# Masked attention with exact splits: the zero products ahead of each chunk's weighted sums

## Chip, cores and metric

The kernel runs on one core of one Trainium2 chip. The metric is the device time of one execution in microseconds; a comparison takes medians over several executions on the same chip.

## What is computed

A graph-attention layer followed by a mixture of experts, on x (4096 x 128) and adj (4096 x 4096, integers 0 or 1, about 0.2% ones). Cut to what matters:

```python
xn = layernorm(x)
Qn, Kn = unit_rows(xn @ Wq.T), unit_rows(xn @ Wk.T)
att = softmax(where(adj > 0, Kn @ Qn.T, -9e15), axis=1)
prop = att @ xn                        # a row without an edge keeps xn
x = x + 0.5 * prop + 0.5 * xn
xf = layernorm(x)                      # 4096 x 128
gate = top-2 softmax of xf @ Wg + bg + bias, over 8 experts
x = x + sum_e gate[:, e] * (relu(xf @ W1[e] + b1[e]) @ W2[e] + b2[e])
```

## The kernel before, in words

**Precision.** Every float32 operand of a product is split into a float16 high part and a bfloat16 low part, and a product is three matmuls: high by high, high by low, low by high.

**Tiling.** The 4096 rows are 8 chunks (c = 0 to 7) of 512 rows (SUB = 4 tiles of 128). For each chunk the 4096 columns are 16 steps (p = 0 to 15) of 256 columns (two halves of 128), so the main loop has 128 steps, n = 16 c + p. The program is written out instruction by instruction for each engine in its own block (the blocks begin at L382 for SyncE, L445 for GpSimd, L559 for ScalarE, L707 for TensorE, L1008 for VectorE), and the engines meet at semaphores only. Nothing orders the work but these lists and their waits.

**One step.** VectorE's convert (L1024) turns adjacency integers into a mask, four steps ahead. TensorE's scores(n + 2) (L715) adds the mask (four 128-column matmuls, L728) and three 512-column matmuls (L731, L732, L733) in each of two PSUM banks. ScalarE's exps(n + 2) (L601) takes the exponential of both (L610) and the float16 high part (L612). VectorE's low(n + 2) (L1095, L1101) forms the low part. TensorE's attend(n) (L782) multiplies them with the rows of xn: for each of two halves and each of the four tiles s of the chunk, three matmuls (L789, L791, L793), 24 in a step.

**The weighted sums.** ps_o holds, for the four tiles s of the chunk, 128 sums and, from a column of constants in xa, the denominator (129 columns of 256). Tiles 0 and 1 lie in one PSUM bank, tiles 2 and 3 in another. All 16 x 24 products of a chunk accumulate there (start=False). Before the first of them, at p = 0, TensorE waits until VectorE has read the sums of the chunk before (semaphore o_free, L935) and calls clear() (L906): two matmuls with one row of zeros as weights (zero1, 1 x 128) against 512 zeros, with start=True, one for each bank. VectorE's finish(c) (L1136), at p = 15, waits for the last attend of the chunk, forms the reciprocals (L1140 to L1143) and adds the scaled sums to base (L1147, four instructions, the last signals o_free).

**What hangs on a chunk's end.** During the next chunk's steps: residual at p = 0 (L1151), second_stats at p = 1 (L1161; its L1169 signals l2_st), a power on GpSimd (second_rstd, L496, L499), normalise at p = 3 (L1171; its drain L1179 signals l2_x), transposes on TensorE at p = 4 (L888, L892; TURN_X), the high part on ScalarE (L645) and the low part on VectorE at p = 5 (L1185), gate products at p = 6, ranking at p = 7, weights at p = 9. After chunks 1, 3, 5 and 6 a group of chunks is complete: count at p = 10 (L873), route_rows and route_slots on VectorE at p = 11 and 12 (L1238 to L1268; L1267 writes the slots, the drain behind it signals rows_ok), and GpSimd's scatter (L515): two indirect DMAs for each 128 rows, 16 for a group of two chunks (L523). GpSimd works in order: second_rstd(c), split_rows(c), gather of an older group, scatter; so second_rstd of chunk 2 stands behind the scatter of group 0, and that of chunk 4 and chunk 6 behind those of groups 1 and 2.

**Expert tiles.** From c = 3, p = 5 on, most steps carry one sorted tile of a finished group (two in chunk 7): hidden(m) (L813) on TensorE between scores and attend, its ReLU on ScalarE (L629), the splits on VectorE (L1108, L1110), project(m) (L826) a step later. In the steps at p = 0 of chunks 4 and 6 a tile is there, in those of chunks 5 and 7 none. Steps after n = 127 finish the last tiles, with keep_busy matmuls into ps_o; then the last chunk is done densely, expert by expert.

Of the kernel before, what the change touches and what calls it, by code (L numbers as in the profile page):

```python
# [13 lines left out]
P = 128  # L14
SUB = 4
# [12 lines left out]
def gnn_moe_layer(nc, x, adj, Wq, Wk, Wg, bg, bias, W1, b1, W2, b2, out):  # L28
    N, D = x.shape
# [5 lines left out]
    S = N // SW  # L35
# [34 lines left out]
    def group_of(c):  # L70

        return next(g for g, cs in enumerate(GROUPS) if c in cs)

    def ends_group(c):

        return c < LAST and GROUPS[group_of(c)][-1] == c
# [3 lines left out]
    for g in range(len(GROUPS)):  # L80
# [4 lines left out]
        while left:  # L85
            c, p = divmod(n0, S)
# [14 lines left out]
    def tiles(n):  # L101

        return at_step.get(n, [])
# [9 lines left out]
    def projected(n):  # L113

        return [m for m in range(M_T) if STEP_OF[m] + (1 if STEP_OF[m] < C * S - 1 else LAG) == n]
# [9 lines left out]
    with ExitStack() as ctx:  # L125
        def sb(name, shape, dt):
            return ctx.enter_context(nc.sbuf_tensor(name, shape, dt))

        def ps(name, shape, dt):
            return ctx.enter_context(nc.psum_tensor(name, shape, dt))  # L130

        def sem(name):
            return ctx.enter_context(nc.semaphore(name))
# [4 lines left out]
        xa = sb("xa", [P, T, D + 1], F16)  # L138
# [6 lines left out]
        e_h = sb("e_h", [P, ER, PAIR * CH], F16)  # L145
# [20 lines left out]
        zero1 = sb("zero1", [1, 2 * D], F16)  # L166
# [67 lines left out]
        ps_o = ps("ps_o", [P, SUB, 2 * P], F32)  # L234
# [59 lines left out]
        o_free = sem("o_free")  # L294
# [45 lines left out]
        def tile(m, t):  # L340

            return m[:, bass.ds(t, 1), :].rearrange("p a d -> p (a d)")
# [364 lines left out]
        def _(pe):  # L707
            M = nc.tensor
# [6 lines left out]
            def scores(n, u):  # L715

                pe.wait_ge(conv, n + 1)
                p = n & (S - 1)
                ch = bass.ds(((n >> (S.bit_length() - 1)) & (C - 1)) * CH, CH)
                for b in range(PAIR):  # L720
                    v = PAIR * n + b
                    if v >= 3:
                        pe.wait_ge(e_ok, v - 2)
                    o = ps_s[:, v % 3, :]
                    j = bass.ds(p * SW + b * P, P)

                    for s in range(SUB):
                        M.matmul(o[:, s * P:(s + 1) * P],  # L728
                                 noedge[:, bass.ds(n & (RING - 1), 1), s, b * P:(b + 1) * P].rearrange("p a j -> p (a j)"),
                                 mask_i[:], start=(s == 0), stop=False, skip_group_check=True)  # L730
                    M.matmul(o, kqh[:, 1, j], kqh[:, 0, ch], start=False, stop=False, skip_group_check=True)  # L731
                    M.matmul(o, kqh[:, 1, j], kql[:, 0, ch], start=False, stop=False, skip_group_check=True)  # L732
                    M.matmul(o, kql[:, 1, j], kqh[:, 0, ch], start=False, stop=True,  # L733
                             skip_group_check=True).then_inc(s_ps, 1)
# [47 lines left out]
            def attend(n, p, u):  # L782

                pe.wait_ge(el_ok, n + 1)
                for b in range(PAIR):
                    j = p * PAIR + b
                    for s in range(SUB):
                        w = slice(b * CH + s * P, b * CH + (s + 1) * P)
                        M.matmul(ps_o[:, s, 0:D + 1], e_h[:, u, w], tile(xa, j), start=False, stop=False,  # L789
                                 skip_group_check=True)  # L790
                        M.matmul(ps_o[:, s, 0:D], e_h[:, u, w], tile(xl, j), start=False, stop=False,  # L791
                                 skip_group_check=True)
                        mm = M.matmul(ps_o[:, s, 0:D + 1], e_l[:, u, w], tile(xa, j), start=False, stop=True,  # L793
                                      skip_group_check=True)
                mm.then_inc(pv, 1)
# [92 lines left out]
            def transposes(c):  # L888

                pe.wait_ge(l2_x, c + 1)  # L890
                for s in range(SUB):
                    mm = M.transpose(ps_z[:, s * P:(s + 1) * P], xc[:, 0, s, :], ident[:])  # L892
                mm.then_inc(t_ps, 1)
# [9 lines left out]
                    mm = M.matmul(o, x2l[:, i], wgh[:], start=False, stop=True)  # L903
                mm.then_inc(g_ps, 1)

            def clear():  # L906

                for s in range(0, SUB, 2):
                    M.matmul(ps_o[:, s:s + 2, :], zero1[:, 0:P], zero1[:].unsqueeze(1).broadcast_to([1, 2, 2 * D]),
                             start=True, stop=True, skip_group_check=True)  # L910

            def keep_busy():

                for _ in range(2):
                    M.matmul(ps_o[:, 2:4, :].rearrange("p s d -> p (s d)"), ident_h[:], kqh[:, 1, 0:CH], start=True, stop=True,
                             skip_group_check=True)
# [7 lines left out]
            for n in range(C * S):  # L924
                c, p = divmod(n, S)
                u = p % 2
                if n + 2 == S - CH // SW:
                    pe.wait_ge(kth_ok, C)
                    pe.wait_ge(ktl_ok, C)
                if n < C * S - 2:  # L930
                    scores(n + 2, u)
                before_n = sum(len(tiles(i)) for i in range(n))
                if p == 0:
                    if c > 0:
                        pe.wait_ge(o_free, c)  # L935
                    clear()
                if c > 0 and p == TURN_X:
                    pe.wait_ge(h_ok, before_n)
                    transposes(c - 1)
                elif c > 0 and p == GATE:  # L940
                    pe.wait_ge(h_ok, before_n)
                    gate(c - 1)
                elif c > 0 and p == COUNT and ends_group(c - 1):
                    pe.wait_ge(h_ok, before_n)
                    count(group_of(c - 1))
                if tiles(n):
                    if p == TURN_X + 1:
                        pe.wait_ge(t_l, c)
                    elif p == GATE + 1:
                        pe.wait_ge(g_rd, c)  # L950
                    elif p == COUNT + 1 and ends_group(c - 1):
                        pe.wait_ge(c_rd, group_of(c - 1) + 1)
                for m in tiles(n):
                    load_owner(m)
                for i, m in enumerate(tiles(n)):
                    pe.wait_ge(h_ok, m - i)
                    hidden(m, z_of(m))
                if n == 2 * S:
                    pe.wait_ge(b2_moved, 48)
                    pe.wait_ge(wff_h, PIECES)  # L960
                    pe.wait_ge(w_l, 1 + PIECES)
                attend(n, p, n % ER)
                for m in projected(n):
                    project(m, owners[m])
                for m in turned_at(n):
                    turn_rows(m)
# [462 lines left out]
```

## Time and profile before

| | |
|---|---|
| median of 3 runs | 645.62 us (644.55, 645.62, 646.15) |
| the profiled execution, its own time | 647.09 us |
| its span, first to last instruction | 645.3 us |
| mean granted TensorE clock in it | 0.976 |
| TensorE matmul busy | 572.8 us, 89% of the span |
| VectorE busy | 492.4 us, 76% |
| ScalarE busy | 432.1 us, 67% |
| GpSimd busy | 203.2 us, 31% |
| main loop (n = 0 to 127) | from about 74 to 564 us |

The profiled execution is one of many, 1.47 us above the median of the others; times inside it are read from the start of the span. Matmuls are pipelined: a row's length contains the way through the array, so what a matmul costs in a stream is the distance from its start to the next start, not its length. A bracket at the end of a row says how long the engine had been idle before it, and what released it.

### The profile page before, as it was taken

The numbers are of one execution on the slowest core, as the hardware profiler recorded it, in microseconds if no ns is written. First come the engines' busy times: TensorE is split into PE (matmuls) and PEld (weight loads), VectorE is DVE, ScalarE is ACT, GpSimd is POOL, SyncE is SP. The second block draws the span as 40 slices with busy tenths as digits, with TensorE's granted clock in tenths as the row PEclk, the third lists the DMA queues.
The fourth block names the chain that finished last, engine by engine and source line by source line (L and its number), as shares of the span: only waits on it lengthen the run. The fifth ranks groups of instructions, "written<-read, shape, count | busy, mean of one in ns | idle before, by whom it ended". The sixth has DMA issues, their size and how long they took to land.

```text
span 645.3 us, 18534 instructions
## 1 busy us (share of the span) xinstructions
PE 572.8 (89%) x6773; PEld 436.6 (68%) x6871; DVE 492.4 (76%) x1133; ACT 432.1 (67%) x745; POOL 203.2 (31%) x186
## 2 busy tenths in 40 slices
PE   2565799999999987999999999999999998978884
PEld 2344577777777766777777777777777776756553
DVE  6989577787697866768777878787778787676487
ACT  2567788677767764777677667777766775645473
POOL 4777000020020482001103864211037643405450
PEclk9679899999999998999999999999999998989999
DMA  9700666873553444444444655544446522223331
GB/s 255 275 1 2 196 191 218 284 238 134 197 196 132 152 172 169 148 165 149 165 160 152 205 188 174 181 149 165 160 149 209 184 57 73 64 67 92 103 92 50
DMA packets 64648, 98.64 MB, mean 153 GB/s; under 512 B 4120, under 2 KB 45872, under 8 KB 64560
## 3 DMA queue, kind: packets, MB, share of 16 engines
q1 hardware_dynamic: 58592, 87.83, 40.2%
q0 software_dynamic: 3584, 7.35, 3.9%
q10 hardware_dynamic: 2384, 2.26, 1.3%
q8 instruction: 59, 0.97, 0.6%
q14 instruction: 29, 0.24, 0.1%
HBM read 80.63 MB, written 16.78 MB: 151 GB/s over the span
## 4 chain that ended last, share of the span: by engine, by line
PE 67%; issue 10%; DVE 9%; DVEq 5%; POOL 4%; ACT 3%; DMA 1%; ACTq 0%
PE ps_s L733 9%; PE ps_o L789 8%; PE ps_o L793 8%; PE ps_o L791 7%; PE ps_s L728 7%; PE ps_s L731 7%; PE ps_s L732 4%; POOL xs_rows L523 3%; PE ps_y L838 2%; PE ps_y L833 2%; PE ps_z L821 2%; PE ps_y L839 1%; PE ps_y L840 1%; PE ps_t L804 1%; DVE base L1321 1%
## 5 line engine op out<-in xcount | busy, mean ns | idle before, releaser
L610 ACT ACTIVATE e_f<-ps_s 128x512 f32<-128x512 f32 x256 | 152.5, 597 | 104.2 <-PE ps_s L733 103.2
L1101 DVE TENSOR_TENSOR e_l<-e_f,e_h 128x1024 bf16<-128x1024 f32 x128 | 159.5, 1246 | 79.9 <-ACT e_h L612 76.3
L793 PE MATMUL ps_o<-xa,e_l 128*128 128x129 f16 x1024 | 182.6, 222 | 0.0
L789 PE MATMUL ps_o<-xa,e_h 128*128 128x129 f16 x1024 | 182.5, 222 | 0.0
L791 PE MATMUL ps_o<-xl,e_h 128*128 128x128 bf16 x1024 | 182.3, 220 | 0.0
L612 ACT ACTIVATE e_h<-e_f 128x1024 f16<-128x1024 f32 x128 | 135.3, 1057 | 4.1
L789 PEld LDWEIGHTS ps_o<-xa,e_h 128*128 128x128 f16 x1024 | 100.7, 98 | 8.3 <-issue 2.5
L791 PEld LDWEIGHTS ps_o<-xl,e_h 128*128 128x128 f16 x1024 | 101.1, 99 | 5.9
L728 PE MATMUL ps_s<-mask_i,noedge 128*128 128x128 bf16 x1024 | 99.5, 220 | 3.1 <-ACT kqh L586 2.4
L733 PE MATMUL ps_s<-kqh,kql 128*128 128x512 f16 x256 | 97.7, 382 | 5.1 <-issue 0.2
L793 PEld LDWEIGHTS ps_o<-xa,e_l 128*128 128x128 bf16 x1024 | 100.7, 98 | 0.0
L523 POOL DMA_INDIRECT xs_rows<-w_in,idx x56 | 62.8, 1122 | 117.9 <-issue 117.9
L731 PE MATMUL ps_s<-kqh 128*128 128x512 f16 x256 | 97.5, 381 | 0.0
L728 PEld LDWEIGHTS ps_s<-mask_i,noedge 128*128 128x128 bf16 x1024 | 73.7, 98 | 34.5 <-ACT kqh L586 2.6
L1026 DVE TENSOR_SCALAR noedge<-adj_in 128x1024 bf16<-128x1024 int32 x128 | 95.4, 746 | 1.3
L499 POOL TENSOR_TENSOR rstd<-veps,half 128x4 f32<-128x4 f32 x8 | 14.8, 1849 | 203.4 <-DVE veps L1169 203.4
L732 PE MATMUL ps_s<-kql,kqh 128*128 128x512 bf16 x162 | 61.8, 381 | 0.0
L619 ACT ACTIVATE w_in<-ps_t 128x256 f16<-128x256 f16 x84 | 31.1, 383 | 31.7 <-PE ps_t L804 30.6
L540 POOL DMA_INDIRECT xt_yg<-ys_rows,idx x32 | 38.6, 1208 | 27.1 <-DVEq L1132 18.8
L733 PEld LDWEIGHTS ps_s<-kqh,kql 128*128 128x128 bf16 x256 | 25.2, 98 | 30.5 <-issue 0.6
L629 ACT ACTIVATE w_in<-ps_z,b1c 128x128 f32<-128x128 f32 x128 | 39.2, 357 | 7.8 <-PE ps_z L823 6.1
L1110 DVE TENSOR_TENSOR w_in<-w_in 128x256 bf16<-128x256 f32 x84 | 35.7, 425 | 6.3
(211 smaller groups left out, 1040.9 us busy)
## 6 DMA issues: line engine op xcount, KB each, us to landing
adj_in<-in_adj_dram SPq DMA_DIRECT2D x32, 2048.0 KB, 8.7
xs_rows<-xs SPq DMA_DIRECT2D x18, 256.0 KB, 8.9
xs<-xs_rows SPq DMA_DIRECT2D x18, 256.0 KB, 2.9
ys_rows<-w_in SPq DMA_DIRECT2D x18, 256.0 KB, 2.5
base<-in_x_dram SPq DMA_DIRECT2D x4, 512.0 KB, 7.1
out_dram<-base SPq DMA_DIRECT2D x8, 256.0 KB
w_in<-in_L_ffn_W_dram ACTq DMA_DIRECT2D x1, 1024.0 KB, 9.5
xs_rows<-w_in,idx POOLq DMA_INDIRECT x56
```

The lines of the kernel that those rows point to most:

```text
L523: nc.gpsimd.indirect_dma_start(out=xs_d[g], out_offset=bass.IndirectOffsetOnAxis(ap=idx[:, k, t:t + 1], axis=0), in_=x2r[:, i // SUB, i % ...
L610: A.activation(e_f[:, n % 2, b * CH:(b + 1) * CH], ps_s[:, v % 3, :], ACT.Exp, scale=SC).then_inc(e_ok, 1)
L612: A.activation(e_h[:, u], e_f[:, n % 2], ACT.Copy).then_inc(eh_ok, 1)
L728: M.matmul(o[:, s * P:(s + 1) * P], noedge[:, bass.ds(n & (RING - 1), 1), s, b * P:(b + 1) * P].rearrange("p a j -> p (a j)"), mask_i[:], ...
L731: M.matmul(o, kqh[:, 1, j], kqh[:, 0, ch], start=False, stop=False, skip_group_check=True)
L732: M.matmul(o, kqh[:, 1, j], kql[:, 0, ch], start=False, stop=False, skip_group_check=True)
L733: M.matmul(o, kql[:, 1, j], kqh[:, 0, ch], start=False, stop=True, skip_group_check=True).then_inc(s_ps, 1)
L789: M.matmul(ps_o[:, s, 0:D + 1], e_h[:, u, w], tile(xa, j), start=False, stop=False, skip_group_check=True)
L791: M.matmul(ps_o[:, s, 0:D], e_h[:, u, w], tile(xl, j), start=False, stop=False, skip_group_check=True)
L793: mm = M.matmul(ps_o[:, s, 0:D + 1], e_l[:, u, w], tile(xa, j), start=False, stop=True, skip_group_check=True)
L1026: V.tensor_scalar(noedge[:, bass.ds(n & (RING - 1), 1)].rearrange("p a s j -> p (a s) j"), adj_in[:, b, :, q * SW:(q + 1) * SW], 0, None, ...
L1101: V.tensor_tensor(e_l[:, u], e_f[:, n % 2], e_h[:, u], ALU.subtract).then_inc(el_ok, 1)
```

## The change

The function clear() and its two calls' worth of zero products go. In the first step of a chunk the wait for o_free moves into attend, behind the wait for the low parts, and so behind hidden(m) where the step has a tile. The first product of the chunk in each of the two banks (j = 0, tiles 0 and 2, the high-by-high one) carries start=True; all others stay as they are. zero1 is still set in memory.

```diff
             def attend(n, p, u):
 
                 pe.wait_ge(el_ok, n + 1)
+                if p == 0 and n > 0:
+                    pe.wait_ge(o_free, n // S)
                 for b in range(PAIR):
                     j = p * PAIR + b
                     for s in range(SUB):
                         w = slice(b * CH + s * P, b * CH + (s + 1) * P)
-                        M.matmul(ps_o[:, s, 0:D + 1], e_h[:, u, w], tile(xa, j), start=False, stop=False,
+                        M.matmul(ps_o[:, s, 0:D + 1], e_h[:, u, w], tile(xa, j),
+                                 start=(j == 0 and s % 2 == 0), stop=False,
                                  skip_group_check=True)
...
-            def clear():
-
-                for s in range(0, SUB, 2):
-                    M.matmul(ps_o[:, s:s + 2, :], zero1[:, 0:P], zero1[:].unsqueeze(1).broadcast_to([1, 2, 2 * D]),
-                             start=True, stop=True, skip_group_check=True)
-
...
                 before_n = sum(len(tiles(i)) for i in range(n))
-                if p == 0:
-                    if c > 0:
-                        pe.wait_ge(o_free, c)
-                    clear()
                 if c > 0 and p == TURN_X:
```

## Rows read from the trace of the kernel before

**Rows 1.** The page: lines of the chain that ended last, with their shares of the span.
```profile
PE ps_s L733 9%; PE ps_o L789 8%; PE ps_o L793 8%; PE ps_o L791 7%; PE ps_s L728 7%; PE ps_s L731 7%; PE ps_s L732 4%; POOL xs_rows L523 3%; PE ps_y L838 2%; PE ps_y L833 2%; PE ps_z L821 2%; PE ps_y L839 1%; PE ps_y L840 1%; PE ps_t L804 1%; DVE base L1321 1%
```

**Rows 2.** Line L909, the clears: count, length min/median/max; idle before them (us, times).
```profile
L909 PE MATMUL ps_o<-zero x16: 374/379/385, 74.3 to 492.2; 1*128 1x512 f16 x16
...
  issue: 2.1, 5
  DVE base L1147: 1.6, 3
```

**Rows 3.** Timeline of TensorE, step n = 1: start us, length us, engine line operation.
```profile
77.32 0.38 PE L731 MATMUL ps_s<-kqh 128*128 128x512 f16 x1
...
77.75 0.38 PE L733 MATMUL ps_s<-kqh,kql 128*128 128x512 f16 x1
77.97 0.22 PE L789 MATMUL ps_o<-xa,e_h 128*128 128x129 f16 x1
```

**Rows 4.** Timeline of TensorE at the start of chunk 5, the clears between the rows.
```profile
361.79 0.38 PE L733 MATMUL ps_s<-kqh,kql 128*128 128x512 f16 x1
...
362.63 0.23 PE L789 MATMUL ps_o<-xa,e_h 128*128 128x129 f16 x1
```

**Rows 5.** Timeline of VectorE and TensorE at the start of chunk 1.
```profile
123.54 1.13 DVE L1147 SCALAR_TENSOR_TENSOR base<-ps_o,den,base 128x128 f32<-128x128 f32 x4
...
124.72 0.60 PE L909 MATMUL ps_o<-zero 1*128 1x512 f16 x2
125.25 0.23 PE L789 MATMUL ps_o<-xa,e_h 128*128 128x129 f16 x1
```

**Rows 6.** Who waited for whom on TensorE: us in total, times, longest.
```profile
PE ps_z L821 <- issue: 6.0, 6, 2.4
```

**Rows 7.** Timeline, chunks 2 and 3: VectorE, GpSimd, then TensorE, up to L892.
```profile
216.51 0.17 DVE L1267 CAST idx<-slot_f 128x16 int32<-128x16 f32 x1
...
236.05 1.23 DVE L1101 TENSOR_TENSOR e_l<-e_f,e_h 128x1024 bf16<-128x1024 f32 x1 [0.36 <-ACT e_h L612]
237.19 0.69 DVE L1026 TENSOR_SCALAR noedge<-adj_in 128x1024 bf16<-128x1024 int32 x1
...
217.58 1.60 POOL L523 DMA_INDIRECT xs_rows<-w_in,idx  x1 [27.41 <-issue]
...
236.23 1.88 POOL L523 DMA_INDIRECT xs_rows<-w_in,idx  x1 [0.30 <-issue]
...
241.91 1.06 POOL L499 TENSOR_TENSOR rstd<-veps,half 128x4 f32<-128x4 f32 x1
...
237.23 0.22 PE L789 MATMUL ps_o<-xa,e_h 128*128 128x129 f16 x1
...
244.29 0.63 PE L892 MATMUL ps_z<-ident,xc 128*128 128x128 f32 x4 [3.80 <-DVEq L1179]
```

**Rows 8.** Timeline, chunks 4 and 5: VectorE's slots, GpSimd's scatter and the power behind.
```profile
346.28 0.18 DVE L1267 CAST idx<-slot_f 128x16 int32<-128x16 f32 x1
...
347.24 1.05 POOL L523 DMA_INDIRECT xs_rows<-w_in,idx  x1 [34.28 <-issue]
...
368.14 0.96 POOL L523 DMA_INDIRECT xs_rows<-w_in,idx  x1 [0.30 <-issue]
369.28 1.98 POOL L499 TENSOR_TENSOR rstd<-veps,half 128x4 f32<-128x4 f32 x1 [0.18 <-DVE veps L1169]
```

**Rows 9.** Timeline of VectorE, then TensorE, in chunk 5, up to the transposes.
```profile
371.37 1.23 DVE L1101 TENSOR_TENSOR e_l<-e_f,e_h 128x1024 bf16<-128x1024 f32 x1 [0.41 <-ACT e_h L612]
...
373.12 1.11 DVE L1177 TENSOR_SCALAR xc<-base,mv,rstd 128x128 f32<-128x128 f32 x4
374.47 1.60 DVE L1101 TENSOR_TENSOR e_l<-e_f,e_h 128x1024 bf16<-128x1024 f32 x1 [0.25 <-ACT e_h L612]
...
375.66 0.27 PE L892 MATMUL ps_z<-ident,xc 128*128 128x128 f32 x1
```

**Rows 10.** Busy time behind the wait of L892: stretch, length, PE, PEld, DVE, ACT, POOL, clock, DMA.
```profile
245.30:248.70 3.40, 3.18 (x26) 2.62 (x25) 3.40 (x4) 0.64 (x2) 1.69 (x1) 0.50 1.03 390
```

## The prediction

> **What bounds the kernel now.** I read the page's chain first: the lines that head it are those of scores and attend, and the TensorE lines named there sum to 59% of the span [rows 1]. So in the main loop TensorE hands its own next instruction on. The view of who waited for whom says the same from the other side: its long waits there are few, six in front of L821 with 2.4 us as the longest [rows 6] and one of 3.80 in front of L892 in chunk 3 [rows 7]. A microsecond of TensorE's stream is therefore worth a microsecond, unless one of these waits swallows it.
>
> **What a clear costs.** A matmul's row is longer than its place in the stream, so I take distances between starts. In an ordinary step L731 starts 0.43 us before L733, two 512-column matmuls, and L733 0.22 before the first L789 of attend [rows 3]. At the start of chunk 5 the same distance from L733 to L789 is 362.63 - 361.79 = 0.84 us, with the two clears between them [rows 4]. The clears cost 0.84 - 0.22 = 0.62 us: 0.43 for twice 512 columns and 0.19 around them, where the array goes from 128 rows of weights to one row and back. Five clears are of this kind, those of chunks 0, 4, 5, 6 and 7: the view of line L909 has five whose idle time nothing released and three that waited for VectorE's L1147 [rows 2].
>
> The Trainium skill (TensorE: Matmul & The Clock Gate, section Back-to-back issue gap) puts a sustained 512-column matmul at about 131 ns; an estimate by that page has 0.26 us for a pair and about 2.2 us for the whole change. Two of them take 0.43 in the dense stream of rows 3: the trace disagrees.
>
> **Where o_free is waited for** (chunks 1, 2, 3) the wait stays: VectorE's four L1147 end at 123.54 + 1.13 = 124.67, the clear starts at 124.72, and the first L789 at 125.25 [rows 5]. Without the clears L789 starts where the clear did, and 0.53 us go. In the other chunks TensorE reaches the wait when it did before (or later by hidden(m), in chunks 4 and 6), and there it has long been met. Before chunk 0 there is none. The other wait now ahead of it, for the low part, comes first in the program already and is met at every chunk's start. The flag itself I cost at nothing: the first of each four L728 carries it already, and no wait or gap stands in front of these or behind them.
>
> **What is late next.** A clear that goes brings TensorE's stream forward by 0.5 to 0.6 us against everything that was started before. Four things follow the end of a chunk.
>
> (1) The low parts. VectorE is furthest behind at p = 3. In chunk 3 it was done with low(n) before it began to wait for the next, at 236.05 - 0.36 = 235.69, and TensorE starts attend(n) at 237.23 [rows 7]: at least 1.5 us of room, which covers 0.62.
>
> (2) Normalise and the transposes. VectorE is behind after finish, residual and statistics, and has caught up when it waits for ScalarE, 0.41 us at p = 2 and 0.25 at p = 4 [rows 9]; together 0.66, just over 0.62, so it follows TensorE in full by L1185 at p = 5, on which the expert tiles wait. The transposes have room of their own: normalise ends at 374.23, L892 starts at 375.66 without a wait [rows 9]. The waits of L821 on such chains [rows 6] begin at a TensorE instruction and move with it.
>
> (3) The power behind scatters 1 and 2. In chunk 5 GpSimd is free 0.18 us before VectorE's statistics arrive [rows 8]; with these 0.62 earlier the scatter holds the power and it loses about 0.45. But it ends at 371.26, 1.86 us before its reader at 373.12 [rows 8, 9]: covered. Chunk 7 is alike.
>
> (4) The power behind scatter 0. Here nothing covers it. The slots are written at 216.5, the 16 indirect DMAs run from 217.58 to 241.9, the power to 242.97, normalise follows, and L892 starts at 244.29 after 3.80 us of idle TensorE [rows 7]. This scatter starts ten microseconds ahead of chunk 3's clear and does not move with it. The clear of chunk 3 makes TensorE wait 0.53 longer and gains nothing in itself. The clears of chunks 0 to 2 do count, as VectorE's slots come in step with TensorE.
>
> **A term that comes back.** Scatter 0 takes 24.3 us, the 16 of scatter 1 take 347.24 to 369.10, 21.9 [rows 7, 8]. A DMA with no convert near its end takes 0.96 [rows 8]; the longest, 236.23 + 1.88 = 238.11, ends 0.23 after the convert that ran from 237.19 to 237.88 [rows 7]. This convert follows a low part that waited 0.36 us for ScalarE [rows 7], hence for TensorE. With TensorE 0.53 earlier that wait goes, the convert ends 0.36 earlier, the DMA with it, and the power, normalise and L892 follow. So chunk 3 gives 0.36 by this road. The bounds are 0 and, if this DMA escaped the convert altogether, 1.88 - 0.96 = 0.92; I take 0.36, since the DMA wants to end at 237.19, when the convert (then 236.83 to 237.52) still runs.
>
> The Trainium skill (SBUF — State Buffer, section Who interferes with whom) has it that VectorE and GpSimd share a port pair under an exclusive lock; by that rule, the trace agrees.
>
> **Sum.** Chunk 0: 0.62. Chunks 1 and 2: 2 x 0.53 = 1.06. Chunk 3: 0.36. Chunks 4 to 7: 4 x 0.62 = 2.48. Together 4.52 us. Against the profiled execution's own time, 647.09 - 4.5 = 642.6; against the median, 645.62 - 4.52 = 641.1. The two differ by 1.47, about what one stretch at the lower clock costs (C below). About 0.3%, 1.9 us, is what a measurement of this kernel can tell from no change.
>
> **Rivals.**
> *A. A clear is worth less than the starts show.* Only the streamed columns return (0.43 a pair; the 0.19 around them turn up elsewhere, as a later weight load): 7 x 0.43 + 0.36 = 3.4 us, 642.2. Against it: the step without a clear has no such gap [rows 3]. Chance 0.08. The Trainium skill (TensorEngine Tiling (Array Packing), section Key Properties) says that a change of tiling mode drains the array; by that rule, the 0.19 go with the clears. Or the two matmuls overlap and half of their streaming is all that returns: 7 x 0.22 + 0.36 = 1.9 us, 643.7, near what the page on the clock gate would give; the dense starts of rows 3 speak against it. Chance 0.02.
>
> *B. More is swallowed.* If scatter 0 were started by something that TensorE does not pace, chunks 0 to 2 would be lost to the wait of 3.80 as well: 4.5 - 1.7 = 2.8 us, 642.8. For it: the release is not named. Against: from L1267 to the first indirect DMA are 1.07 us here and 0.96 at scatter 1 [rows 7, 8], the same link. Or the 2.4 us in front of L821 [rows 6], in chunk 7, hold all of chunks 4 to 7: 2.0 us, 643.6. Against: VectorE's work ahead of it waits again and again for ScalarE. Together 0.12.
>
> *C. The clock.* After the wait of 3.80 us TensorE ran at half the granted clock (1.2 instead of 2.4 GHz) for 3.4 us [rows 10] and lost 1.7. That wait becomes a little longer, the others shift. One more such stretch leaves 2.8 us of gain, 642.8, chance 0.09; one fewer gives 6.2, 639.4, chance 0.06.
>
> *D. Slower: scatter 0 falls worse between the converts.* Its place is GpSimd from 217.6 to 241.9, ahead of L892, where every microsecond counts in full. Without the 0.36 the change brings 4.16 us, so it decides from where the scatter grows by 4.2, to 28.5 us. If all 16 took the longest length seen, 16 x 1.88 + 15 x 0.30 = 34.6 [rows 7], that is 10.3 more, and 645.62 + 10.3 - 4.2 = 651.8. Against: the first half of it keeps its place against VectorE, a step has one convert and room for two DMAs of 0.96 + 0.30, and scatter 1, in other phases, is shorter, not longer. Chance 0.03.
>
> *E. The flag does not begin the bank for its second tile.* Then the sums would be wrong, not the time; it leaves the forecast as it is.
>
> **Numbers.** The forecast's own case holds 0.60. Its uncertainty, some 0.7 us for the term of chunk 3, the room of 0.66 against 0.62 and the spread of medians, gives 640.1 to 642.1. With A, B and one more stretch of clock the range goes up to 643.4, with one fewer down to 639.4. Faster by over 0.3% (below 643.7): 0.86. Same: 0.11, from the worse ends of A, B and C, singly or together. Slower by over 0.3%: 0.03, D.
>
> **What would show it.** In the changed profile: no L909; L733 and the first product of a chunk 0.22 us apart in chunks 0, 5 and 7, and in chunks 1 to 3 the first product 0.05 behind the end of L1147; the wait in front of L892 in chunk 3 at 3.80 + 0.53 - 0.36, about 4.0 us; the first indirect DMA of scatter 0 at 217.58 - 1.68 = 215.9, of scatter 1 at 347.24 - 1.68 - 0.36 - 0.62 = 344.6; and about 4.5 us less at the end. I am wrong if the scatters start where they did, if a new wait for e_l (L1101) appears in the first steps of a chunk, or if a stretch at half clock is there that was not.

## The result, and the profile after

The changed kernel has a median of 641.75 us (6 runs, 641.0 to 643.3), the kernel before one of 645.75 in the same comparison (6 runs, 644.55 to 646.54). The ratio is 0.9937, with a 95% interval of 0.9923 to 0.9952: 3.1 to 5.0 us faster, 4.1 in the middle. Forecast were 641.1 and a gain of 4.52.

The profiled execution took 642.14 us, its span is 640.4 (before 645.3), the mean granted clock 0.981 (before 0.976). Its page has the same picture, with TensorE's matmuls at 568.2 us where they were 572.8, and again L733 and behind it the three lines of attend (8% each) at the head of the chain. No L909 is left:

```profile
PE 568.2 (89%) x6757; PEld 437.0 (68%) x6855; DVE 491.7 (77%) x1133; ACT 431.6 (67%) x745; POOL 202.8 (32%) x186
...
PE 68%; issue 10%; DVE 9%; DVEq 4%; POOL 4%; ACT 3%; DMA 1%; ACTq 0%
```

Line numbers have moved. The three products of attend are L791, L794 and L796, low is L1094, the convert L1019, finish L1140, statistics L1162, the drain behind normalise L1172, the transposes L895, hidden L824.

**The spans hold something that is not the change.** The timeline of TensorE in the changed kernel has the scores just ahead of the first attend here, the columns as in [rows 3]:

```profile
71.99 0.40 PE L728 MATMUL ps_s<-mask_i,noedge 128*128 128x128 bf16 x4 [0.73 <-ACT e_f L610]
```

Before, the row of the same instruction starts at 73.35. The 1.36 us arise ahead of everything that the diff touches, and over all profiled executions of this document the L733 ahead of the first product starts anywhere between 72.1 and 74.6. So I compare stretches inside the loop, not the two spans.

**The starts of chunks.** The timeline of TensorE in the changed kernel, at chunk 0, at chunk 1 with VectorE's finish ahead of it, and at chunk 5 (answers to [rows 4, 5]):

```profile
72.65 0.38 PE L733 MATMUL ps_s<-kqh,kql 128*128 128x512 f16 x1
72.87 0.22 PE L791 MATMUL ps_o<-xa,e_h 128*128 128x129 f16 x1
...
121.53 1.13 DVE L1140 SCALAR_TENSOR_TENSOR base<-ps_o,den,base 128x128 f32<-128x128 f32 x4
122.31 0.38 PE L733 MATMUL ps_s<-kqh,kql 128*128 128x512 f16 x1
122.81 0.22 PE L791 MATMUL ps_o<-xa,e_h 128*128 128x129 f16 x1
...
357.80 0.38 PE L733 MATMUL ps_s<-kqh,kql 128*128 128x512 f16 x1
358.01 0.22 PE L791 MATMUL ps_o<-xa,e_h 128*128 128x129 f16 x1
```

From L733 to the first product are now 0.22 us in chunks 0 and 5, the distance of an ordinary step. In chunk 1 it is 0.50, as TensorE still waits for finish. L1140 ends at 122.66, and the product starts 0.15 behind it, not 0.05. In all eight chunks, in us (a tile's products lie between the two in chunks 4 and 6):

| chunk | 0 | 1 | 2 | 3 | 4 | 5 | 6 | 7 |
|---|---|---|---|---|---|---|---|---|
| L733 to first product, before | 0.85 | 0.94 | 0.94 | 0.94 | 1.19 | 0.84 | 1.19 | 0.85 |
| after | 0.22 | 0.50 | 0.50 | 0.50 | 0.55 | 0.21 | 0.56 | 0.21 |
| gone | 0.63 | 0.44 | 0.44 | 0.44 | 0.64 | 0.63 | 0.63 | 0.64 |
| forecast | 0.62 | 0.53 | 0.53 | 0.36, by the scatter | 0.62 | 0.62 | 0.62 | 0.62 |

The row "gone" sums to 4.49 us. The forecast's 4.52 is not a sum over the same things: at the starts it wants 4.69 (5 x 0.62 and 3 x 0.53), of which chunk 3's 0.53 is swallowed and 0.36 comes back by the scatter.

**Chunk 3.** The timeline of VectorE, then GpSimd, then TensorE, in the changed kernel (answers to [rows 7]):

```profile
230.95 1.23 DVE L1094 TENSOR_TENSOR e_l<-e_f,e_h 128x1024 bf16<-128x1024 f32 x1
232.09 0.69 DVE L1019 TENSOR_SCALAR noedge<-adj_in 128x1024 bf16<-128x1024 int32 x1
232.69 1.22 DVE L1094 TENSOR_TENSOR e_l<-e_f,e_h 128x1024 bf16<-128x1024 f32 x1
233.83 0.69 DVE L1019 TENSOR_SCALAR noedge<-adj_in 128x1024 bf16<-128x1024 int32 x1
...
214.67 1.59 POOL L523 DMA_INDIRECT xs_rows<-w_in,idx  x1 [27.41 <-issue]
...
233.31 1.43 POOL L523 DMA_INDIRECT xs_rows<-w_in,idx  x1 [0.30 <-issue]
235.05 0.95 POOL L523 DMA_INDIRECT xs_rows<-w_in,idx  x1 [0.30 <-issue]
...
238.56 1.05 POOL L499 TENSOR_TENSOR rstd<-veps,half 128x4 f32<-128x4 f32 x1
...
240.93 1.09 PE L895 MATMUL ps_z<-ident,xc 128*128 128x128 f32 x4 [3.80 <-DVEq L1172]
```

The wait of 0.36 us ahead of the low part is gone, and the DMA of 1.88 us has become one of 1.43. In both kernels it ends 0.23 or 0.22 us behind its convert: here 233.31 + 1.43 against 233.83 + 0.69. The wait ahead of the transposes is 3.80 us, what it was. From the first product of chunk 2 to L895 are 67.45 us, before 67.91 (176.38 to 244.29): 0.46 less. Of this, 0.45 is the DMA that ends sooner. The 0.44 that went at chunk 3's own start is no part of it: it made TensorE begin its wait sooner, and the wait stayed 3.80 since its end came sooner by as much.

**The account.** From loop start to loop end (the L733 ahead of the first product to the start of the last attend) before has 488.96 us and after 485.01: 3.95 less. Up to the first product of chunk 7 they are 418.52 and 414.08, 4.44 less. Counted as the forecast counts, with the 0.46 by the scatter in place of chunk 3's own 0.44, the terms sum to 4.51. What is missing in 3.95 is given back in chunk 7: from its first to its last attend it is 70.44 us before and 70.93 after. In either kernel a stretch at half the granted clock lies in it, and it stands at other instructions. The timeline of TensorE and the busy time by windows in the changed kernel, at its wait of 2.40 us ahead of L824 and behind it:

```profile
536.11 0.23 PE L824 MATMUL ps_z<-w_in,w1h 128*128 128x128 f16 x1 [2.40 <-issue]
...
536.10:537.50 1.40, 1.28 (x17) 1.00 (x18) 0.59 (x1) 0.00 (x0) 0.00 (x0) 1.00 0.17 47
537.60:541.00 3.40, 3.40 (x30) 3.11 (x29) 2.28 (x9) 1.84 (x6) 0.00 (x0) 0.51 0.00 0
```

The columns are those of [rows 10]: TensorE ran 1.4 us at 1.00 after the wait, then 3.4 us at 0.51. None of the kernels of experiments 2 to 12 has a clear in chunk 7. With one such stretch in it their chunk 7 takes 70.44 to 70.93 us (2, 4, 8, 9 and 12), with none 69.17 to 69.44 (3, 5, 6, 7 and 10), with two 72.20 (11). So a stretch costs 1.0 to 1.8 us there, and 0.49 is no more than its place makes from one execution to the next; it needs no clear to explain it. Span against span: 1.36 ahead of the loop, 3.95 in it, and the part behind it 0.36 longer, 4.95 together.

### The profile page after: what moved, and what is told of

The parts are those of the page before. It is cut to its first block, busy times and chain, and to the rows that moved or that the text cites. A ratio compares the mean times of both kernels' runs of the same rounds, so it can differ in the third digit from the quotient of the medians.

```text
span 640.4 us, 18508 instructions
## 1 busy us (share of the span) xinstructions
PE 568.2 (89%) x6757; PEld 437.0 (68%) x6855; DVE 491.7 (77%) x1133; ACT 431.6 (67%) x745; POOL 202.8 (32%) x186
## 3 DMA queue, kind: packets, MB, share of 16 engines
q10 hardware_dynamic: 2384, 2.26, 1.3%
## 4 chain that ended last, share of the span: by engine, by line
PE 68%; issue 10%; DVE 9%; DVEq 4%; POOL 4%; ACT 3%; DMA 1%; ACTq 0%
PE ps_s L733 9%; PE ps_o L791 8%; PE ps_o L796 8%; PE ps_o L794 8%; PE ps_s L728 7%; PE ps_s L731 7%; PE ps_s L732 4%; POOL xs_rows L523 3%; PE ps_y L841 2%; PE ps_y L836 2%; PE ps_z L824 2%; PE ps_y L842 1%; PE ps_t L807 1%; PE ps_y L843 1%; PE ps_z L826 1%
## 5 line engine op out<-in xcount | busy, mean ns | idle before, releaser
L1094 DVE TENSOR_TENSOR e_l<-e_f,e_h 128x1024 bf16<-128x1024 f32 x128 | 159.5, 1246 | 76.2 <-ACT e_h L612 71.8
L791 PE MATMUL ps_o<-xa,e_h 128*128 128x129 f16 x1024 | 182.5, 222 | 0.4
L796 PE MATMUL ps_o<-xa,e_l 128*128 128x129 f16 x1024 | 182.7, 222 | 0.0
L794 PE MATMUL ps_o<-xl,e_h 128*128 128x128 bf16 x1024 | 182.4, 220 | 0.0
L791 PEld LDWEIGHTS ps_o<-xa,e_h 128*128 128x128 f16 x1024 | 100.7, 98 | 7.9 <-issue 1.7
L794 PEld LDWEIGHTS ps_o<-xl,e_h 128*128 128x128 f16 x1024 | 101.2, 99 | 6.3
L733 PE MATMUL ps_s<-kqh,kql 128*128 128x512 f16 x256 | 97.5, 381 | 5.0
L796 PEld LDWEIGHTS ps_o<-xa,e_l 128*128 128x128 bf16 x1024 | 100.7, 98 | 0.0
L1019 DVE TENSOR_SCALAR noedge<-adj_in 128x1024 bf16<-128x1024 int32 x128 | 95.2, 744 | 1.3
L733 PEld LDWEIGHTS ps_s<-kqh,kql 128*128 128x128 bf16 x256 | 25.1, 98 | 30.5 <-issue 0.6
```

The lines of the kernel that those rows point to most:

```text
L1019: V.tensor_scalar(noedge[:, bass.ds(n & (RING - 1), 1)].rearrange("p a s j -> p (a s) j"), adj_in[:, b, :, q * SW:(q + 1) * SW], 0, None, ...
L1094: V.tensor_tensor(e_l[:, u], e_f[:, n % 2], e_h[:, u], ALU.subtract).then_inc(el_ok, 1)
```

## The experiments

The theory: a clear costs what the starts show, 0.43 us of columns and 0.19 around them where the array changes between 128 rows and one. In chunk 3 the clear is swallowed by the wait for a scatter that was started earlier, and only its effect on one DMA comes through. In chunks 4 to 7 nothing swallows it. The rivals are A (only the columns return), B (the waits ahead of hidden swallow chunks 4 to 7) and C (the clock). Each group of four kernels shares its runs of the kernel before: median 646.55 us for the first, 645.33 for the second, 646.34 for the third. Ratios are to these.

**1. The zeros with 128 rows** (edit of the kernel before; 128 rows of zeros in memory where there was one, as many columns streamed).

```diff
-        zero1 = sb("zero1", [1, 2 * D], F16)
+        zero1 = sb("zero1", [P, 2 * D], F16)
...
-                    ... zero1[:].unsqueeze(1).broadcast_to([1, 2, 2 * D]),
+                    ... zero1[:].unsqueeze(1).broadcast_to([P, 2, 2 * D]),
```

> The kernel before, with its clears in place, but zero1 has 128 rows instead of one, so the array needs no other tiling for them. My theory: the 0.19 us around a pair of clears are the change from 128 rows of weights to one and back, so L733 to the first product of a chunk falls from 0.84 to about 0.65 us in chunks 0, 5 and 7; over the kernel 5 x 0.19 and about 0.1 in each of chunks 1 to 3, some 1.2 us faster than before (ratio 0.998). Rival A (the 0.19 belong to a clear of any shape, or to the flag): the distance stays 0.84 and the time that of before.

Measured: 643.99 us (641.33 to 644.86, 8 runs), ratio 0.995 (0.9933 to 0.9966). The timeline of TensorE at the start of chunk 5:

```profile
359.35 0.38 PE L733 MATMUL ps_s<-kqh,kql 128*128 128x512 f16 x1
359.56 0.59 PE L909 MATMUL ps_o<-zero 128*128 128x512 f16 x2
359.99 0.22 PE L789 MATMUL ps_o<-xa,e_h 128*128 128x129 f16 x1
```

L733 to L789 is 0.64 us where it was 0.84 [rows 4]; the clear starts 0.21 behind L733, and the product 0.43 behind the clear. All five clears without a wait lose 0.20 or 0.21, the three behind a wait 0.08 to 0.10. The loop is 487.90 us, 1.06 less than before. So the 0.19 lie at the change of the number of rows and nowhere else, and rival A's first form falls. The timed gain, 2.2 to 4.3 us by its interval, is more than the 1.06 that the loop explains; the rest is open. The mean granted clock of these 8 executions is 0.983, that of the 21 before 0.978, so a part of it may be the clock; no run separates the two. In its profile the transposes of chunk 3 are not followed by a stretch at half clock.

**2 and 3. Six pairs of clears at the start of chunk 3, and of chunk 5** (edits of the changed kernel, with clear() back in; only c differs). **4. The changed kernel again**, beside them.

```diff
+                if c == 3 and p == 0:
+                    pe.wait_ge(o_free, c)
+                    for _ in range(6):
+                        clear()
```

> The changed kernel, with six pairs of clears ahead of the first product of chunk 3 alone (its flags stay). The pairs cost TensorE 12 x 0.216 + 0.19, about 2.8 us of stream there. My theory: they are swallowed by the wait in front of the transposes, which is set by scatter 0 on GpSimd; that wait falls from 3.8 to 1.1 us, and what is left is only what the moved converts do to the indirect DMAs, between -0.5 and 0.9 us. Rival (TensorE's stream counts everywhere): 2.8 us slower than the changed kernel, 644.5.

> The changed kernel, with the same six pairs ahead of the first product of chunk 5 alone. My theory: nothing swallows them there, the power behind scatter 1 has room; 2.8 us slower than the changed kernel, about 644.5, and every later start 2.8 later. Rival B (the long wait in chunk 7 in front of the expert tile, 2.4 us, is set by something that TensorE does not pace): that wait falls to nothing and the kernel is at most 0.5 us slower.

> The changed kernel once more, for the spread between executions. My theory: ratio to before 0.993 to 0.995 (3.2 to 4.5 us faster). In the profiled execution of it the main loop began 1.36 us earlier than in that of before, ahead of anything that the change touches; if this is where a stretch at half clock falls in the prologue, the start will lie between 72.0 and 73.4 again, and the distances inside the loop (0.63 for chunk 0, 0.45 for chunks 1 to 3) will repeat to 0.02. Rival: the early start belongs to the change, then it is at 72.0 again.

Measured: the changed kernel again 642.95 us (641.44 to 643.61, 6 runs), ratio 0.994 (0.9925 to 0.9954). With six pairs in chunk 3 642.55 (4 runs), ratio 0.9946 (0.9927 to 0.9966). With six pairs in chunk 5 645.4 (10 runs), ratio 0.9987 (0.997 to 1.0003). The timeline of TensorE with the pairs in chunk 3, then with the pairs in chunk 5:

```profile
224.11 0.38 PE L733 MATMUL ps_s<-kqh,kql 128*128 128x512 f16 x1
224.51 2.76 PE L912 MATMUL ps_o<-zero 1*128 1x512 f16 x12
227.21 0.23 PE L791 MATMUL ps_o<-xa,e_h 128*128 128x129 f16 x1
...
241.07 0.63 PE L895 MATMUL ps_z<-ident,xc 128*128 128x128 f32 x4 [1.27 <-DVEq L1182]
```

```profile
359.30 0.38 PE L733 MATMUL ps_s<-kqh,kql 128*128 128x512 f16 x1
359.62 2.76 PE L912 MATMUL ps_o<-zero 1*128 1x512 f16 x12
362.31 0.23 PE L791 MATMUL ps_o<-xa,e_h 128*128 128x129 f16 x1
...
541.66 0.23 PE L824 MATMUL ps_z<-w_in,w1h 128*128 128x128 f16 x1 [2.26 <-issue]
```

In chunk 3 the same products cost nothing: they take 3.10 us from L733, 2.60 more than the 0.50 of the changed kernel, and the wait of L895 shrinks from 3.80 to 1.27. From the first product of chunk 2 the transposes start after 67.54 us, in the changed kernel after 67.45. In chunk 5 they take 3.01 instead of 0.21, and the time rises by 2.45 against the fourth kernel. The wait ahead of L824 in chunk 7 is 2.26, in the changed kernel 2.40, where rival B wanted it smaller by the 2.8 that were added: B falls. The 2.45 are near the 2.8 of the stream, but not made of them alone: in this profile the pairs add 2.79 us and chunk 5 behind them 1.3 (experiment 10), and chunk 7, without a stretch at half clock, has 1.7 less.

This fourth kernel also settles the 1.36 us. It is the changed kernel, and its loop starts late (L733 at 74.51; before 74.01, in the first profile 72.65): the early start is no part of the change. Its loop is 484.87 us (485.01 in the first profile), and the distances of the eight chunk starts agree within 0.01.

**5. The power of chunk 2 inside the scatter** (edit of the changed kernel). If the scatter holds the power, and the power L895, then the power between two of its DMAs must take the wait of 3.80 away.

```diff
+                        if g == 0 and 2 * i + k == 10:
+                            second_rstd(2)
...
-                second_rstd(c)
+                if c != 2:
+                    second_rstd(c)
```

> The changed kernel; on GpSimd the power of chunk 2 (L499) stands after the tenth of the 16 indirect DMAs of scatter 0 instead of behind the last. My theory: the wait of 3.8 us in front of the transposes of chunk 3 is set by this order alone, so it goes; but the last six DMAs end about 1.2 us later, TensorE comes 5 us earlier to the first turned rows of group 0 (turn_rows, at the step of the transposes), and waits there instead, 5 us or more: 641 to 644 us, no gain. Rival (the rows are there in time): 3.8 us and the half-clock stretch of 1.7 go, 636.3.

Measured: 645.24 us (641.6 to 650.54, 10 runs), ratio 0.9996 (0.9969 to 1.0023). By the ratios this is 3.8 us slower than the changed kernel (0.9937): the whole gain is lost, and it is more than the 644 at the upper end of what I had expected. The timeline of GpSimd, then of TensorE, and the busy time around the end of the last wait:

```profile
233.03 1.98 POOL L499 TENSOR_TENSOR rstd<-veps,half 128x4 f32<-128x4 f32 x1 [1.33 <-DVE veps L1165]
...
238.90 0.60 PE L898 MATMUL ps_z<-ident,xc 128*128 128x128 f32 x4
...
248.40 0.39 PE L810 MATMUL ps_t<-ident_h,xs 128*128 128x128 f16 x2 [7.54 <-DMA xs<-xs_rows]
```

```profile
243.70:253.90 10.20, 5.50 (x34) 3.85 (x35) 0.00 (x0) 2.61 (x5) 2.25 (x3) 0.50 0.71 259
```

The wait ahead of the transposes is gone, and behind them, at the first tile, stands one of 7.54 us for the rows that the scatter writes. The clock is at 0.50 for 10.2 us around it, where the changed kernel has 3.4, and from the first product of chunk 3 to that of chunk 4 are 71.20 us instead of 67.42. The cause of the 3.80 is shown, the place of the power behind the scatter, and so is that taking this wait away by itself costs time.

**6. The same, with the tiles of group 0 two steps later.** **8. The tiles later, alone.** Both are edits of the changed kernel; the sixth has the fifth's as well.

```diff
-        n0 = max(n0, ready)
+        n0 = max(n0 + (2 if g == 0 else 0), ready)
```

> As the run before it, and the expert tiles of group 0 begin two steps later (p = 7 of chunk 3). My theory: now neither the transposes nor the rows are late; 3.8 us of wait and the 1.7 us lost in the half-clock stretch behind it go, 636.3 us, and scatter 0 no longer sets anything. Rival: the rows are late still, or the two steps turn up at the end: 640 or more.

> The changed kernel with the expert tiles of group 0 two steps later and GpSimd's order left alone. My theory: the wait in front of the transposes stays 3.8 us, since the power sets it, and the time is that of the changed kernel within 0.7 us. Rival (the tiles' place is what costs): 2 us or more faster.

Measured: the sixth 637.63 us (636.45 to 640.3, 4 runs), ratio 0.988 (0.9845 to 0.9915); the eighth 641.6 (641.0 to 642.33, 4 runs), ratio 0.9931 (0.9906 to 0.9956), the changed kernel's own. The timeline of TensorE in the sixth, then the busy time behind its transposes:

```profile
238.06 0.60 PE L898 MATMUL ps_z<-ident,xc 128*128 128x128 f32 x4
...
248.24 0.29 PE L810 MATMUL ps_t<-ident_h,xs 128*128 128x128 f16 x2 [1.71 <-DMA xs<-xs_rows]
```

```profile
238.00:246.00 8.00, 8.00 (x112) 6.51 (x110) 5.08 (x7) 6.12 (x10) 5.05 (x5) 1.00 0.69 271
```

The transposes don't wait, no stretch at half clock follows, and 1.71 us of waiting for the rows are left. In the eighth the wait ahead of the transposes is 3.81 us, as expected. The two edits gain some 3.7 us together (ratios 0.988 and 0.9937). By itself the later start of the tiles gains nothing (0.9931), and the moved power loses 3.8 (0.9996).

**7. o_free for each bank** (edit of the changed kernel). VectorE signals after two of its four L1140, and TensorE waits for each bank when it comes to it.

```diff
-                if p == 0 and n > 0:
-                    pe.wait_ge(o_free, n // S)
...
+                        if j == 0 and n > 0 and s % 2 == 0:
+                            pe.wait_ge(o_free, 2 * (n // S) - 1 + s // 2)
...
-                last.then_inc(o_free, 1)
+                    if s % 2 == 1:
+                        last.then_inc(o_free, 1)
```

> The changed kernel, with o_free counted once for each bank: VectorE signals after its second and its fourth L1147, TensorE waits for the first ahead of tile 0 and for the second ahead of tile 2. My theory: the first bank is free 0.4 us before TensorE comes, the second just as it comes, so the distance from L733 to the first product in chunks 1 to 3 falls from 0.50 to 0.22 us: 0.28 in chunks 1 and 2 each, and in chunk 3 only by way of the converts; 0.6 to 0.8 us faster than the changed kernel, 641.0. Rival (the 0.50 are another cost of the first product): no distance changes.

Measured: 639.93 us (638.85 to 640.56, 4 runs), ratio 0.9905 (0.9881 to 0.9929). The timeline of TensorE at the start of chunk 1 and at the transposes of chunk 3:

```profile
122.61 0.38 PE L733 MATMUL ps_s<-kqh,kql 128*128 128x512 f16 x1
122.83 0.22 PE L791 MATMUL ps_o<-xa,e_h 128*128 128x129 f16 x1
...
240.67 0.56 PE L895 MATMUL ps_z<-ident,xc 128*128 128x128 f32 x3 [4.07 <-DVEq L1173]
```

Chunks 1 to 3 have 0.22, 0.21 and 0.22 us from L733. Chunk 3's 0.28 turn up in the wait of L895, which goes from 3.80 to 4.07: the same swallowing as in the second kernel, with the opposite sign. The edit moves 0.56 us by its own mechanism (2 x 0.28), and its loop, 482.84 us, is 2.17 shorter than the changed kernel's. About 1.5 of that is chunk 7, which has no stretch at half clock in this profile (69.44 us against 70.93). The profiles of experiments 3, 5, 6 and 10 lack it too, without this edit, so the execution alone can bring it; whether the edit helps, I don't know. The intervals of the two ratios (0.9881 to 0.9929 here, 0.9923 to 0.9952 for the changed kernel) overlap a little.

**9. One pair at the start of chunk 3** (the second kernel's edit with range(1)), for the term of 0.36.

> The changed kernel with one pair of clears ahead of the first product of chunk 3 alone. My theory: from the first product of chunk 2 to the transposes of chunk 3 (L895) the changed kernel takes 67.45 us and the one before 67.91; the 0.46 are the low part that need not wait for ScalarE and the convert behind it, on which an indirect DMA of scatter 0 ends. So here the convert falls 0.45 later again and the distance is 67.9, though it was 67.54 with six pairs. Rival (the transposes wait for nothing that TensorE moves): 67.45 to 67.55.

Measured: one execution, 642.95 us, so only its rows say something. The timeline of VectorE, GpSimd and TensorE:

```profile
233.68 1.23 DVE L1104 TENSOR_TENSOR e_l<-e_f,e_h 128x1024 bf16<-128x1024 f32 x1 [0.36 <-ACT e_h L612]
234.83 0.69 DVE L1029 TENSOR_SCALAR noedge<-adj_in 128x1024 bf16<-128x1024 int32 x1
...
233.85 1.89 POOL L523 DMA_INDIRECT xs_rows<-w_in,idx  x1 [0.31 <-issue]
...
241.92 1.09 PE L895 MATMUL ps_z<-ident,xc 128*128 128x128 f32 x4 [3.79 <-DVEq L1182]
```

Everything of [rows 7] is back with the one clear: the low part's wait of 0.36, the DMA of 1.89, and 67.89 us from the first product of chunk 2 to the transposes, 0.44 more than in the changed kernel. The second kernel, with six pairs, has 67.54: most of the loss is gone again there. Its scatter shows how: the last two DMAs that a convert lengthens are the 13th and the 15th there (1.66 and 1.54 us), here the 12th and the 13th (1.67 and 1.89). The larger delay has put the converts beside other DMAs.

**10. Six pairs in chunk 5, with 128 rows** (the third kernel with zero1 as in the first).

> The six pairs ahead of chunk 5 again, but with zeros of 128 rows. In the run with one row a stretch at half clock followed them with no wait before it, and chunk 5 took 1.3 us more than their stream. My theory: products of one row do not hold the clock, those of 128 rows do: L733 to the first product 2.8 us (12 x 0.216 and 0.22), the granted clock stays at 1.0 behind them, from the first product of chunk 5 to that of chunk 6 62.7 us instead of 64.05. Rival (zeros, or chance): a half-clock stretch follows here as well.

Measured: 643.8 us (642.15 to 646.64, 10 runs), ratio 0.9966 (0.995 to 0.9982). By the ratios it is 1.4 us faster than the third kernel (0.9987, 0.997 to 1.0003), but the two intervals overlap. At the pairs the two differ by 0.20 (2.81 against 3.01 us from L733 to the first product). In the two profiles the rest lies behind them. The busy time in the stretch behind the first product, in the third kernel, then in this one:

```profile
362.31:365.70 3.39, 3.39 (x33) 3.07 (x33) 1.70 (x3) 0.00 (x0) 2.48 (x4) 0.54 0.60 235
```

```profile
361.13:364.50 3.37, 3.37 (x45) 2.73 (x44) 3.12 (x7) 0.26 (x1) 2.46 (x4) 1.00 0.65 257
```

After six pairs of one row TensorE ran at 0.54 of the clock, though it had waited for nothing (33 matmuls in 3.39 us). After six pairs of 128 rows it ran at 1.00 (45 in 3.37). From the first product of chunk 5 to that of chunk 6 are 64.05 us and 62.51; the changed kernel, without pairs, has 62.72. This is one profile each. The mean granted clock over the ten executions is 0.979 in the third kernel and 0.978 in this one, so it is not shown that the one row of the zeros brings the stretch: the rival, chance, stands.

**11 and 12. Everything together** (the edits of 5, 6 and 7; the twelfth has == 11 where the eleventh has == 10).

> The changed kernel with o_free for each bank, the power of chunk 2 after the tenth indirect DMA of scatter 0, and group 0's tiles two steps later. My theory: the gains add, since without the wait in front of the transposes nothing in chunk 3 swallows the 0.28 of its bank; 637.6 - 0.8 = 636.8 us, and the wait for group 0's rows (1.71 us) grows by the 0.8. Rival (the rows of group 0 set chunk 3 as the power did): 637.6, that wait longer by all of it.

> As the run before, with the power after the eleventh DMA: GpSimd waited 1.3 us for the statistics there. My theory: the scatter ends about 1.2 us earlier, the wait for group 0's rows shrinks by as much: 635.7 us. Rival (the rows are late for another reason, as the transfer of the rows): the time of the run before.

Measured: 637.9 us (637.29 to 638.18, 4 runs), ratio 0.9871 (0.9854 to 0.9887), and 638.13 (637.28 to 638.84, 4 runs), ratio 0.9879 (0.986 to 0.9898). The timeline of TensorE at the first tile of group 0, in the eleventh, then in the twelfth:

```profile
246.53 0.28 PE L810 MATMUL ps_t<-ident_h,xs 128*128 128x128 f16 x2 [2.43 <-DMA xs<-xs_rows]
```

```profile
248.01 0.28 PE L810 MATMUL ps_t<-ident_h,xs 128*128 128x128 f16 x2 [1.72 <-DMA xs<-xs_rows]
```

The gains don't add: 636.8 and 635.7 were expected, and 637.9 and 638.13 are nearer the rival's 637.6, that the rows of group 0 now set chunk 3. What comes sooner ahead of chunk 3 is waited for at the rows of group 0: 1.71 us in the sixth kernel, 2.43 here. The twelfth gets 0.7 of it back and is not measurably faster. All three beat both kernels, by 1.2 to 1.3% of the time before.

## Why the prediction was right, and where it was not

**The sum held**: 641.1 forecast, 641.75 measured, inside its range. Its terms add up to 4.52 us, and what the rows show for the same terms is 4.51. That this is so close is in part luck: two clears behind a wait gave 0.18 less together, chunk 3 gave 0.10 more, the five without a wait 0.07 more. The cause is the one that it named; experiments 1 to 3 and 9 show its parts separately. Step by step:

- **A clear without a wait, 0.62 us**: 0.63 or 0.64 in all five. The split into 0.43 and 0.19 is confirmed by experiment 1, and with it rival A's first form falls. Its second form wanted 0.22 for the streaming; 0.43 stand in experiment 1's row.
- **A clear behind a wait, 0.53 us: mis-sized, 0.44.** The step says that "L789 starts where the clear did". It starts 0.50 behind L733, where in experiment 1 the clear stands 0.40 behind it, for the same finish. So a tenth of a microsecond of the start of attend had been hidden by the clear. The rows place it: before, the weight load of the clear starts 0.05 us behind the end of L1147 and the clear with it; now the weight load of attend starts 0.12 behind the end of L1140 (122.78 and 122.66), and the product 0.03 behind the load. Why attend's load starts 0.07 later than the clear's is not settled.
- **Chunk 3, swallowed except for 0.36: the road is right, the term mis-sized at 0.46.** Experiment 2 shows the swallowing, experiment 9 the road back through the convert and the DMA. The idle ahead of the low part is longer than its bracket, as the row ahead of it overlaps: 1.88 became 1.43, 0.45 less, and the rest of the chain followed. The wait of L892 was forecast at about 4.0 and stayed 3.80: what the clear's going (0.44, not 0.53) added to the wait, the earlier end of the scatter took off again.
- **Scatters in step**: forecast at 215.9 and 344.6, which is 214.5 and 343.2 with the 1.36 us of the early start; they stand at 214.67 and 343.24.
- **The power behind scatter 1, a wrong statement without a price.** I had the scatter hold the power, since VectorE's statistics would come 0.62 earlier and GpSimd not. The row, GpSimd's timeline in the changed kernel, still has the 0.18 of [rows 8]:

```profile
343.24 1.05 POOL L523 DMA_INDIRECT xs_rows<-w_in,idx  x1 [34.29 <-issue]
...
365.29 1.98 POOL L499 TENSOR_TENSOR rstd<-veps,half 128x4 f32<-128x4 f32 x1 [0.18 <-DVE veps L1162]
```

  The statistics (L1169, now L1162) end 9.70 us behind the start of the last L789 (now L791) of chunk 4 in either kernel. That product stands ahead of chunk 5's clear, and between the two VectorE works off its own backlog behind finish. So the clear that I had counted in is not on their path, and they moved no further than the scatter did. I had called this backlog by name under (2) and forgot it under (3).
- **Rival B**, chunks 4 to 7 swallowed: refuted by experiment 3. Its other form, scatter 0 not paced by TensorE: the scatter moved with the stream, 0.13 off the forecast.
- **Rival C's price is wrong where I took it from.** I wrote that TensorE "lost 1.7" in the stretch at half clock behind L892. It lost it there and was not late: from L892 to the first L821 behind it are 6.20 us before (244.29 to 250.49), of which 0.71 are a wait. L821 comes 1.2 us behind the end of VectorE's low part of the turned rows (L1185, 249.28), for which this step waits; that end lies 4.98 us behind the start of the transposes with the stretch (before, after) and without it (experiment 1). In experiments 1 and 2 no such stretch follows, and it is 6.10 us with a wait of 2.26; in the changed kernel one follows, and it is 6.10 us too. The next wait takes up what the clock gives. In chunk 7 and in chunk 5 it does not: 69.17 to 69.44 us against 70.44 to 70.93, and 62.51 or 62.72 against 64.05. So a stretch costs 0 to 1.8 us, by what stands behind it. The clock made 0.49 us of difference in chunk 7 here, and this, not a clear, is what lies between the 4.44 up to chunk 7 and the 3.95 of the loop.
- **Rival D**, a worse fall of the converts: the scatter, from its first DMA to the power, went from 24.33 us to 23.89. The mechanism is there, as experiment 9 shows with the opposite sign, but its size is under half a microsecond: with the power behind it, the scatter takes 23.9 to 24.3 us in all profiles. That this DMA ends 0.22 or 0.23 us behind its convert holds in the kernel before, the changed one and the ninth, and in scatter 0 for every lengthened DMA but the first (0.47). It is no rule for all: in scatter 1 of the changed kernel the DMA that starts at 344.59 takes its 0.96 us, though the convert beside it (345.33 to 346.04) ends 0.49 us later.
- **Rival E**, a flag that does not begin the bank for its second tile: it does begin it. The flag stands on tiles 0 and 2 alone, and the sums of tiles 1 and 3 come out right.

The comparison of the sum with the profiled execution (642.6 forecast, 642.14 measured) hit with errors that partly cancel, the 1.36 us ahead of the loop against the 0.49 of chunk 7 and the 0.36 behind the loop. The medians don't have this problem, and they are what I would compare.

## What to carry to other kernels

Read the price of a matmul from the distance between its neighbours' starts with and without it. It contains the change of the array's rows (0.19 us here for a pair, as much as half its columns), and zeros of full height already save that. For each saving, follow the next wait of the same engine to what started its releaser: if that was started earlier than the edit, the saving is swallowed, and what is worth changing is the order on the releasing engine (here one power ahead of six DMAs of a scatter and tiles two steps later: 3.7 us gained together, nothing by the tiles alone, 3.8 lost by the power alone). And before a difference of two profiles is explained, subtract what arose ahead of the change, here 1.36 of 4.95 us.

## What the runs showed of the hardware

- A pair of one-row matmuls among matmuls of 128 rows costs 0.19 to 0.21 us beyond its columns; six pairs in a row cost it once (3.01 against 2.81 us). The Trainium skill (TensorEngine Tiling (Array Packing), section Key Properties) has a change of tiling mode drain the array; if one row against 128 is such a change, the trace agrees.
- After twelve one-row matmuls of 512 columns without any wait the granted clock fell to 0.54 for 3.4 us in one profile (chunk 5), and not in another, where they stood in chunk 3. After twelve of 128 rows it stayed at 1.00. That is one profile each, and the clock averaged over ten executions of either kernel does not differ (0.979 and 0.978), so I take it as seen, not as a rule.
- The same 3.4 us at half clock cost nothing behind chunk 3's transposes (6.10 us with and without, where VectorE is waited for) and 1.0 to 1.8 us in chunk 7.
- An indirect DMA's issue on GpSimd, 0.95 us by itself, lasted 1.43, 1.88 and 1.89 us beside a convert of VectorE in scatter 0, and ended 0.22 to 0.23 us behind its end; others, in scatter 1, lasted 0.96 beside one.
- A flag (start=True) on the first product into a bank serves both tiles in it; no zero products are needed ahead of them.
